# The output projection's bank read by VectorE alone in a cross-attention kernel

## The diff under test

The copy to YP by ScalarE and the addition by GpSimd go, with the buffer YP. VectorE reads bankA and XB and writes Y, after the scaling of cT and before the row statistics of C. What waited for the copy to free bankA now waits for Y.

```diff
@@ GpSimd, after the two operations on nmax_b
-                if late:
-                    pool.wait_ge(yp_copied, t - 1)
-                    pool.wait_ge(xb_ready, t - 1)
-                    if since(t, 3):
-                        pool.wait_ge(y_out, 16 * (t - 2))
-                    nc.gpsimd.tensor_tensor(Y[:, :, :], YP[:, :, :], XB[:, (ring - 2) % RING],
-                                            ALU.add).then_inc(y_ready, 1)
@@ ScalarE, after exp_of_slot(7)
-                if late:
-                    act.wait_ge(yp_done, t - 1)
-                    if since(t, 3):
-                        act.wait_ge(y_ready, t - 2)
-                    nc.scalar.activation(YP[:, :, :], A_ps[:, :].rearrange("p (n h) -> p n h", n=NP),
-                                         ACT.Copy).then_inc(yp_copied, 1)
@@ VectorE, end of a step
                 if norm:
                     scaled(t + 3, C_ps, cT, 2, cT_done, v_done, cT_ready)
+                if late:
+                    dve.wait_ge(yp_done, t - 1)
+                    dve.wait_ge(xb_ready, t - 1)
+                    if since(t, 3):
+                        dve.wait_ge(y_out, 16 * (t - 2))
+                    nc.vector.tensor_tensor(Y[:, :, :], A_ps[:, :].rearrange("p (n h) -> p n h", n=NP),
+                                            XB[:, (ring - 2) % RING], ALU.add).then_inc(y_ready, 1)
                 if load or (prep and not maxima and since(t, -1)):
                     row_stats(t + 4, ring, C, c_in, NP, 0)
@@ TensorE, before the transpose of the maxima
                     if since(t, 3):
-                        pe.wait_ge(yp_copied, t - 2)
+                        pe.wait_ge(y_ready, t - 2)
```

More of the change, by code:

```diff
@@ L157, in cross_attention_kernel @@
         OT = sb("OT", [P, COLS])
-        YP = sb("YP", [P, NP, H])
         Y = sb("Y", [P, NP, H])
@@ L221, in cross_attention_kernel @@
         ot_done, ot_ready, yp_done = sem("ot_done"), sem("ot_ready"), sem("yp_done")
-        yp_copied, y_ready = sem("yp_copied"), sem("y_ready")
+        y_ready = sem("y_ready")
         N_W = 5
```

## The program it belongs to

```python
# x: (128, 64, 128)  ctx: (128, 64, 128)  cond: (128, 128), 16 heads of 8 columns
xq  = ada_ln(x,   cond, Wss_q,  bss_q)      # layer norm, scaled and shifted by cond
xkv = ada_ln(ctx, cond, Wss_kv, bss_kv)
q = xq @ Wq + bq
k, v = split(xkv @ Wkv + bkv)
attn = softmax(q @ k.T / sqrt(8))           # per batch and head
out  = (attn @ v).reshape(B, Lq, H)
return x + (out @ Wp + bp)                  # residual and output projection
```

## The kernel as it stood

| | before |
|---|---|
| median of three runs | 334.09 us |
| the profiled execution, its own time | 333.93 us |
| its span in the profile | 332.0 us |
| granted TensorE clock, mean | 0.914 |
| PE busy | 279.4 us (84%) |
| DVE busy | 246.8 us (74%) |
| ACT busy | 196.5 us (59%) |
| POOL busy | 174.3 us (53%) |
| copy to YP, ACT, per step | 0.58 us |
| addition into Y, POOL, per step | 1.28 us |

### One profiled run, no edit

The page is one execution under the profiler, slowest core; times in us unless marked ns, Lnnn a source line. Parts: engine busy times, 40 slices in busy tenths (PEclk is TensorE's granted clock), DMA queues, the critical chain, the costliest instruction groups (busy, mean ns, idle before and its releaser), DMA issues.

```text
span 332.0 us, 11871 instructions
## 1 busy us (share of the span) xinstructions
PE 279.4 (84%) x4653; PEld 219.4 (66%) x4653; DVE 246.8 (74%) x708; ACT 196.5 (59%) x418; POOL 174.3 (53%) x354
## 2 busy tenths in 40 slices
PE   3545637497999999999999999999999998988983
PEld 2523323356686868777777768686868787877882
DVE  8557497676799898989898989888988695454110
ACT  1327424447495958596867777786868664254320
POOL 8337155555357575767675758484857543012011
PEclk9999978578799999999999999999999999599655
DMA  5704798949496969697979697988767594011011
GB/s 173 175 16 108 176 212 211 212 122 232 89 243 167 242 168 225 178 213 192 200 204 206 186 213 198 214 193 204 191 168 193 133 216 112 0 39 38 2 34 32
DMA packets 56431, 52.55 MB, mean 158 GB/s; under 512 B 6196, under 2 KB 43960, under 8 KB 56376
## 3 DMA queue, kind: packets, MB, share of 16 engines
q1 hardware_dynamic: 56376, 51.79, 64.3%
HBM read 9.05 MB, written 4.19 MB: 40 GB/s over the span
## 4 chain that ended last, share of the span: by engine, by line
PE 32%; DVE 31%; issue 15%; ACT 14%; DMA 4%; POOL 3%; POOLq 0%; DVEq 0%; ACTq 0%
PE O L821 7%; DVE bstat L566 7%; DVE nmax L700 6%; ACT XN L455 5%; PE T L808 4%; ACT VB L487 4%; DVE kspread L693 4%; PE bankA L916 4%; PE bankC L869 3%; PE bankC L893 3%; DVE qk L681 3%; DMA QS<-nmaxT 3%; PE S L836 3%; ACT E L467 3%; PE bankA L901 3%
## 5 line engine op out<-in xcount | busy, mean ns | idle before, releaser
L700 DVE TENSOR_REDUCE nmax<-S 128x8 f32<-128x512 f32 x128 | 87.2, 686 | 22.0 <-PE S L836 20.8
L467 ACT ACTIVATE E<-T 128x512 f32<-128x512 f32 x128 | 75.8, 593 | 42.2 <-PE T L808 31.6
L821 PEld LDWEIGHTS O<-VB,E 128*64 128x64 f32 x2048 | 75.4, 145 | 18.5 <-issue 15.4
L821 PE MATMUL O<-VB,E 128*64 128x18 f32 x2048 | 85.7, 217 | 2.3 <-DVE ON L712 2.2
L808 PE MATMUL T<-QS,KS 100*128 100x64 bf16 x1024 | 53.4, 198 | 7.3 <-ACT E L467 3.7
L836 PE MATMUL S<-KS,QS 96*64 96x128 bf16 x1024 | 52.9, 230 | 2.5 <-DVE nmax L700 2.4
L393 POOL TENSOR_TENSOR qk_res<-qk,parts 128x512 f32<-128x512 f32 x32 | 37.0, 1155 | 29.6 <-ACT parts L475 29.6
L836 PEld LDWEIGHTS S<-KS,QS 96*64 96x64 bf16 x1024 | 35.2, 113 | 24.9 <-issue 18.4
L808 PEld LDWEIGHTS T<-QS,KS 100*128 100x128 bf16 x1024 | 40.2, 101 | 13.1 <-ACT E L467 5.2
L693 DVE COPY kspread<-parts 64x512 bf16<-64x512 bf16 x96 | 41.0, 427 | 5.7 <-POOL parts L401 2.2
L475 ACT ACTIVATE parts<-qk 128x512 bf16<-128x512 f32 x32 | 20.1, 627 | 42.2 <-DVE qk L681 42.2
(11 more groups left out here) (85 smaller groups left out, 354.9 us busy)
## 6 DMA issues: line engine op xcount, KB each, us to landing
KS<-kspread SPq DMA_DIRECT2D x96, 256.0 KB, 4.6
QS<-parts SPq DMA_DIRECT2D x96, 128.0 KB, 4.3
C<-in_ctx_dram SPq DMA_DIRECT2D x16, 256.0 KB, 3.8
X<-in_x_dram SPq DMA_DIRECT2D x16, 256.0 KB, 4.3
out_dram<-Y SPq DMA_DIRECT2D x16, 256.0 KB, 3.0
QS<-nmaxT SPq DMA_DIRECT2D x16, 32.0 KB
KS<-head_ones SPq DMA_DIRECT2D x16, 16.0 KB
wss<-in_L_xcond_Wss_q_dram SPq DMA_DIRECT2D x1, 128.0 KB
```

The lines of the kernel that those rows point to most:

```text
L467: nc.scalar.activation(E[:, j % 2, :], T_ps[j % 2][:, :], ACT.Exp, scale=SCALE).then_inc(exp_done[j], 1)
L700: nc.vector.tensor_reduce(nmax[:, :, j, :].rearrange("p h n -> p n h"), S_ps[j % 2][:, :].rearrange("p (n h k) -> p n h k", n=NP, h=2), AX ...
L821: ins = nc.tensor.matmul(O_ps[half][64 * b:64 * b + 64, at:at + VC], E[:, j % 2, (2 * n + b) * L:(2 * n + b + 1) * L], VB[ring][:, 2 * n + ...
```

## A guess before measuring

The prediction took a loop passing VectorE once per step, 16.06 us, as the bound. It summed 334.1 + 9.0 (ten steps of 0.9) - 1.2 (shorter end) = 341.9 us and predicted 342.0 us, range 338.5 to 345.5 us.

## Timing with the edit

The edit cost 3.6% of the run time.

The change makes the kernel slower: 347.52 us median of four runs (345.4 to 353.87) against 334.38 us before, now of four runs too, a ratio of 1.0364 with a 95% interval of 1.0261 to 1.0467. The forecast was 342.0 us, with a range to 345.5 us. Ratios here compare undisturbed executions only, so that they need not be the quotient of two medians.

What follows compares the result with a forecast made beforehand.

Steps and rivals of the forecast that it cites:

- The direction: Whole kernel: predicted slower by over 1%, chance 0.87; within 1% 0.09, faster by over 1% 0.04.
- the place: VectorE's new operation stands between cT and the row statistics, on the chain of waits that returns every 16.06 us.
- The loop: Steps t = 2 to 11: 0.28 us of waiting plus 0.61 us of operation, 0.9 us each, 9.0 us in all.
- nothing would take it up: After the row statistics, up to xT: no idle time there absorbs the 0.9 us delay.
- this idle time: VectorE's 0.17 us between statistics and xT: ended by VectorE itself, so it takes up none of the delay.
- The clock: Steps t = 2 to 11: one price of 0.9 us per step, with no term for TensorE's clock.
- The end: Last step: copy and addition, 0.60 + 1.28 us, become one operation of 0.69 us, giving 1.2 us back.
- The tail: Steps after t = 11: no row statistics and room on VectorE, so no time was added.

## Afterwards

### Why the prediction was wrong

The direction was right and so was the place: the prediction said that VectorE's new addition stands on the loop that sets each step, between cT and the row statistics, and that neither the copy by ScalarE nor the addition by GpSimd was on it. The old kernel with an extra VectorE addition at that place, and both old operations kept, spent 170.4 us on the ten steps with row statistics, as the change does (170.3 us; 160.5 us before). That is the main cause of the outcome: the addition makes xT, the transposed and scaled x that TensorE waits for ahead of its k projection, 0.76 us later in each step. This acts in two ways, through the loop and through TensorE's clock. What failed is that the sum had no term for the clock, neither in the ten steps nor in the tail behind them.

**The loop.** The prediction put the delay at 0.9 us per step, 0.28 us of waiting for the projection and 0.61 us of operation, and said that nothing would take it up. The 0.9 us came out: the row statistics start 0.89 us later behind cT. That nothing takes it up was wrong: the loop grew by 0.58 us, 5.8 us in ten steps instead of 9.0 us. First, 0.13 us came back ahead of xT, where VectorE had idled for 0.17 us. The prediction ruled this idle time out as room, because VectorE itself had ended it. But the transposes that xT reads ended at 195.40 + 0.63 = 196.03 us before, only 0.04 us ahead of the end of the statistics, and with the change 0.93 us ahead of it (183.90 and 184.83 us), and xT then follows the statistics at once. That the late transposes made the idle time is read from these rows and was not tested. Another 0.18 us came back further on, where var_eps, an operation on 8 columns, took 0.34 us beside GpSimd's addition into XB and 0.16 us without it. This is visible also with GpSimd's work kept, since there too var_eps starts only after XB is over. The Trainium skill, "SBUF — State Buffer", section "Who interferes with whom", says that a VectorE tensor_scalar in a two-port mode and a GpSimd operation exclude each other for a whole instruction; the traces agree, with 0.34 us ending 0.03 us behind XB's end in the one case and 0.16 us clear of it in the others. No run moved XB by itself, so for this 0.18 us there are rows but no experiment of its own.

**The clock, the step that failed.** The sum had one price per step and none for TensorE's clock; it took the steady part's full clock of before as given. The later xT left TensorE idle for 0.91 us before every k projection, where it had been idle for 0.15 us. Right behind that wait the granted clock fell from 2.4 to 1.2 GHz in three of the ten steps, for some 3.5 us each, and a pair of steps with a fall took 34.6 us instead of 33.3 us: 3 x 1.3 = 3.9 us. An experiment bears this out: with six useless matmuls on TensorE in that wait (0.75 us), its idle time was 0.23 us, no fall was left in the ten steps, they took 166.4 us instead of 170.3 us, and the kernel took 341.9 us instead of 347.5 us, with the operation on VectorE unchanged. Two more kernels with the 0.91 us, the old one with the extra addition and the one with the change in all but the last five steps, had three falls each in the ten steps (one profiled execution of each kernel). The Trainium skill, "TensorE: Matmul & The Clock Gate", section "A second HAM failure mode: psum-queue depth-cycling", describes short idle times between groups of matmuls that make the clock swing between its two levels; the falls behind 0.91 us of idle agree. Seven of the ten waits of 0.91 us had no fall behind them, and why it was those three is open.

**The end.** The prediction gave back 1.2 us for the copy and addition of the last step. That holds: from the last reader of bankA to the end it is 3.4 us instead of 4.6 us. The rows it took for this were those of step 16, one step early; the same pair of operations stands at the end of step 17, where the 1.2 us fall due.

**The tail.** The prediction let the time from step 12's projection to step 17's stand, as no row statistics follow there. In the profiled execution it is 75.3 us instead of 68.1 us, with the mean granted clock in it at 0.68 instead of 0.79. This is the larger part of the missing clock term. The new path is not to blame: with the change in the last five steps only, the tail took 68.7 us at a clock of 0.79 and the kernel 333.9 us. With the change everywhere but there it was 70.0 us at 0.74, with the filling matmuls 70.9 us at 0.74. So over these kernels the tail is the longer the lower its clock. Before, the clock fell some 22 us into the tail and came back after about 10 us; with the change it fell at nearly the same place and stayed at half for 27 us. What decides this is open, and so is why the mean was as low as 0.68 in that one execution. Its time of 349.3 us also lies above the 345.4 and 345.7 us of two others, so the tail may well cost less than 7 us as a rule; where those two were faster no trace shows.

Together, in the profiled executions: -0.6 at the start, 5.8 for the loop, 3.9 for the falls, 7.2 for the tail, -1.2 at the end, 15.1 us. The forecast had 9.0 - 1.2 = 7.8 us. In the ten steps the two errors, 3.2 us too much for the loop and 3.9 us lacking for the clock, nearly cancelled: 9.8 us against 9.0 us, which is luck. The tail had nothing to cancel it, and without its 7.2 us the profiled execution would lie at 342.1 us, where the forecast was. The range, to 345.5 us, was 2 us too low.

### What to carry to other kernels

Merging two operations of idle engines into one on the engine that sets the loop can cost time in every step, even though total work falls: here 0.61 us of pitch and 0.28 us of waiting, less 0.31 us that came back. Look first at what stands behind the place of insertion: what waits for another engine there, and what a shifted start no longer runs beside. When a change makes TensorE wait anew in every step, price the wait twice, once for the loop and once for the clock, and carry the second price on into the tail: here 0.76 us more of idle time came with 0.58 us in each step, 1.3 us more in three of ten, and 2 to 7 us in the tail. A filler on TensorE in that wait tells the two apart in one run.

### What the runs showed of the hardware

Idle times of TensorE of 0.91 us were followed by a fall of the granted clock from 2.4 to 1.2 GHz in three of ten steps, in each of three kernels; with waits of 0.15 us (the old kernel) and 0.23 us (the filled one) it never fell in ten steps. I had not expected so short a wait to matter. Useless matmuls worth 0.75 us a step made the kernel faster, 341.9 against 347.5 us. A VectorE operation on 8 columns took 0.34 us while a GpSimd addition ran and 0.16 us when none did.
